# First attention: the relative products of an even and an odd head in different halves of the array, apart from each other

## The diff under test

The two relative products that share a bank are now those of an even and an odd head for one block of queries, instead of two blocks of one head. The even head's product (lower half) stands behind the second maximum of the window, the odd head's (upper half) behind the weighing. The bank's place in the ring, and its copy on ScalarE, move behind the second score. The odd product waits for the even one by a semaphore.

```diff
 # ring_places: the order of the banks of pE (4 in a ring)
-    windows(([(LEAD_REL, 1, lambda g: put("r", g))] if A else [])
-            + [(0, 1, lambda g: put("s", g, 0)), (0, 1, lambda g: put("s", g, 1)),
-               (0, 1, lambda g: put("s", g, 2)), (0, 1, lambda g: put("s", g, 3)),
+    windows([(0, 1, lambda g: put("s", g, 0)), (0, 1, lambda g: put("s", g, 1))]
+            + ([(LEAD_REL, 1, lambda g: put("r", g))] if A else [])
+            + [(0, 1, lambda g: put("s", g, 2)), (0, 1, lambda g: put("s", g, 3)),
                (LEAD_TURN, WIN, lambda g: put("t", g // WIN))])
...
         def of_relative(g):
             u, j = divmod(g, WIN)
-            return u, 2 * (j // 4) + 1 - j % 2, 2 * ((j % 4) // 2)
+            return u, 2 * (j // 4), j % 4
...
         def relative_of(u, h, qb):
-            return WIN * u + 4 * (h // 2) + 2 * (qb // 2) + 1 - h % 2
+            return WIN * u + 4 * (h // 2) + qb
...
                 def load_relative(g):
                     sp.wait_ge(s["rel_out"][g % 4], 16 * (g // 4 + 1))
                     if g >= BIASES:
-                        u, h, qb = of_relative(g - BIASES)
-                        sp.wait_ge(s["max_free"], reduced(u, h, qb + 1))
+                        sp.wait_ge(s["max_free"], reduced(*of_relative(g - BIASES)))
...
-                def relative(g):
-                    u, h, qb = of_relative(g)
-                    row = 64 * (h % 2)
-                    if g % WIN == 0:
-                        pe.wait_ge(s["qs_in"][u % BODY], 96 * (u // BODY + 1))
-                    wait(pe, s["pe_free"], at_ring["r", g] - RING + 1)
-                    for k in range(2):
+                def relative(k):
+                    def step(g):
+                        u, h, qb = of_relative(g)
+                        row = 64 * k
+                        if k == 0:
+                            if g % WIN == 0:
+                                pe.wait_ge(s["qs_in"][u % BODY], 96 * (u // BODY + 1))
+                            wait(pe, s["pe_free"], at_ring["r", g] - RING + 1)
+                        else:
+                            pe.wait_ge(s["rel_even"], g + 1)
                         last = nc.tensor.matmul(pE[:, at_ring["r", g] % RING, k * NREL2:(k + 1) * NREL2],
-                                                qs[row:row + K2, u % BODY, h // 2, (qb + k) * P:(qb + k + 1) * P],
+                                                qs[row:row + K2, u % BODY, h // 2, qb * P:(qb + 1) * P],
                                                 rel[row:row + K2, :], start=True, stop=True)
-                    last.then_inc(s["pe_full"], 1)
+                        last.then_inc(s["pe_full" if k == 1 else "rel_even"], 1)
+                    return step
...
 # TensorE's order
-                windows(([(LEAD_REL, 1, relative)] if A else [])
-                        + [(0, 1, scores(0)), (LEAD_MAX, 1, maximum(1, 0)), (0, 1, scores(1)), (LEAD_MAX, 1, maximum(1, 1))]
-                        + ([(0, 1, near_scores(0)), (0, 1, near_scores(1))] if A else [])
+                windows([(0, 1, scores(0)), (LEAD_MAX, 1, maximum(1, 0)), (0, 1, scores(1)), (LEAD_MAX, 1, maximum(1, 1))]
+                        + ([(LEAD_REL, 1, relative(0)), (0, 1, near_scores(0)), (0, 1, near_scores(1))] if A else [])
                         + [(-1, 1, weigh(slice(0, HALF) if A else slice(0, HALF // 2), A))]
+                        + ([(LEAD_REL, 1, relative(1))] if A else [])
                         + [(0, 1, scores(2)), (LEAD_MAX, 1, maximum(0, 0)), (0, 1, scores(3)), (LEAD_MAX, 1, maximum(0, 1))]
...
 # VectorE: the block of the bias tile
-... in1=bias[:, r % BIASES, qb % 2, lo:lo + len(blocks) * P],
+... in1=bias[:, r % BIASES, h % 2, lo:lo + len(blocks) * P],
...
 # ScalarE's order
-                windows(([(LEAD_REL, 1, copy_relative)] if A else [])
-                        + [(0, 1, exp(0)), (0, 1, exp(1))]
-                        + ([(-WIN, WIN, copy_out), (0, 1, exp(2))] if A else [(0, 1, exp(2)), (-WIN, WIN, copy_out)])
+                windows([(0, 1, exp(0)), (0, 1, exp(1))]
+                        + ([(LEAD_REL, 1, copy_relative), (-WIN, WIN, copy_out), (0, 1, exp(2))] if A else [(0, 1, exp(2)), (-WIN, WIN, copy_out)])
                         + [(0, 1, exp(3)), (LEAD_TURN, WIN, copy_max)])
```

More of the change, by code:

```diff
@@ L578, in attend @@
     if A:
-        names, rings = names + " far_max tail_ready band_ready", dict(rings, rel_out=4, bias_in=BIASES)
+        names, rings = names + " rel_even far_max tail_ready band_ready", dict(rings, rel_out=4, bias_in=BIASES)
     s, give_back = semaphores(nc, names, **rings)
@@ L890, in maximum @@
                         nc.vector.tensor_tensor_reduce(out=near[:, u % BANDS, h, qb, lo:lo + len(blocks) * P],
-                                                       in0=second[:, far:HALF], in1=bias[:, r % BIASES, qb % 2, lo:lo + len(blocks) * P],
+                                                       in0=second[:, far:HALF], in1=bias[:, r % BIASES, h % 2, lo:lo + len(blocks) * P],
                                                        scale=1.0, scalar=-3.0e38, op0=ALU.add, op1=ALU.max,
```

## The computation

```python
# x: (8, 1024, 256) float32; 16 heads of 16, 4 groups of keys and values; layernorm before each block
def attention_a(x, Wq, Wk, Wv, Wo, E):            # the first attention, where the change acts
    q, k, v = heads(x @ Wq.T) * 0.25, groups(x @ Wk.T), groups(x @ Wv.T)   # 4 heads share a group
    scores = einsum('bhqd,bhkd->bhqk', q, k)
    dist = clip(pos[None, :] - pos[:, None], -127, 127) + 127
    scores = scores + einsum('bhqd,kqd->bhqk', q, E[dist])                 # relative positions
    return einsum('bhqk,bhkd->bhqd', softmax(scores), v) -> (b, q, h*d) @ Wo.T

x = x + attention_a(layernorm(x));  x = x + ffn(layernorm(x))   # ffn: 32 experts, top 1
x = x + attention_b(layernorm(x));  x = x + ffn(layernorm(x))   # attention_b: 16 heads, biases, no relative term
```

## Where the time went without the edit

| what | before |
|---|---|
| median of three runs | 4719.45 us (4719.28 to 4721.83) |
| the profiled execution, its span | 4735.39 us, 4733.7 us |
| TensorE busy, share of the span | 4273.1 us, 90% |
| VectorE busy | 3331.0 us, 70% |
| ScalarE busy | 2962.5 us, 63% |
| relative products | 1,024, first at 219.4 us, last at 2016.5 us |
| their copies by ScalarE | 302.6 us, 512 of 592 ns |

### Its profile

The page is one execution under the profiler, slowest core; times in us unless marked ns, Lnnn a source line. Parts: engine busy times, 40 slices in busy tenths (PEclk is TensorE's granted clock), DMA queues, the critical chain, the costliest instruction groups (busy, mean ns, idle before and its releaser), DMA issues. The chain is left out here.

```text
span 4733.7 us, 85687 instructions
## 1 busy us (share of the span) xinstructions
PE 4273.1 (90%) x30186; PEld 2259.5 (48%) x30186; DVE 3331.0 (70%) x7282; ACT 2962.5 (63%) x5602; POOL 1234.0 (26%) x1568
## 2 busy tenths in 40 slices
PE   7699999999999999978697978999999999975991
PEld 4355555555555555537465543333333333355661
DVE  5477777777777777737223669999999999945223
ACT  3257777777777777755112427888888888854110
POOL 0044444444444444416101321000000000025005
PEclk9889999999999999988798979999999999987996
DMA  6788888888888888836454862222222222233555
GB/s 186 215 275 268 266 270 272 266 270 264 272 271 269 268 267 266 268 110 209 142 181 131 296 191 50 67 70 71 63 68 70 64 66 69 52 133 115 168 179 153
DMA packets 597662, 846.56 MB, mean 179 GB/s; under 512 B 67895, under 2 KB 477487, under 8 KB 597272
## 3 DMA queue, kind: packets, MB, share of 16 engines
q1 hardware_dynamic: 582776, 805.84, 56.2%
q0 software_dynamic: 12288, 32.80, 2.3%
q10 hardware_dynamic: 2208, 2.90, 0.3%
HBM read 466.57 MB, written 375.41 MB: 178 GB/s over the span
## 5 line engine op out<-in xcount | busy, mean ns | idle before, releaser
L958 ACT ACTIVATE Aa_probs<-Aa_pE 128x512 f32<-128x512 f32 x2048 | 1120.3, 604 | 446.3 <-PE Aa_pE L776 400.9
L880 DVE TENSOR_REDUCE Ba_nm<-Ba_pM 128x1 f32<-128x1024 f32 x1024 | 1236.7, 1222 | 77.9 <-PE Ba_pM L799 70.4
L958 ACT ACTIVATE Ba_probs<-Ba_pE 128x512 f32<-128x512 f32 x2048 | 1112.4, 596 | 162.9 <-PE Ba_pE L753 44.6
L883 DVE TENSOR_REDUCE Aa_mpart<-Aa_pM 128x1 f32<-128x512 f32 x1024 | 704.8, 688 | 399.2 <-PE Aa_pM L811 388.3
L811 PE MATMUL Aa_pM<-attend_k,attend_q 62*128 62x512 f32 (+3 forms) x2688 | 839.6, 397 | 3.0 <-DVE Aa_mpart L890 1.5
L799 PE MATMUL Ba_pM<-attend_k,attend_q 62*128 62x512 f32 x2048 | 759.7, 452 | 23.1 <-DMA attend_q<-q_parts 19.6
L753 PE MATMUL Ba_pE<-attend_q,attend_k 64*128 64x512 f32 x2048 | 749.5, 445 | 0.0
L839 PE MATMUL Ba_pO<-Ba_probs,Ba_vals 128*32 128x256 f32 x8192 | 656.1, 392 | 40.4 <-ACT Ba_probs L958 40.4
L761 PE MATMUL Aa_pE<-attend_q,attend_k 64*128 64x512 f32 (+3 forms) x2048 | 648.8, 376 | 5.1 <-DMA attend_q<-maxima 3.7
L761 PEld LDWEIGHTS Aa_pE<-attend_q,attend_k 64*128 64x128 f32 x2048 | 336.4, 184 | 510.1 <-ACT Aa_probs L958 491.2
L839 PE MATMUL Aa_pO<-Aa_probs,Aa_vals 128*32 128x512 f32 x4096 | 546.3, 605 | 9.4 <-ACT Aa_probs L958 6.9
(11 more groups left out here) (243 smaller groups left out, 4781.7 us busy)
## 6 DMA issues: line engine op xcount, KB each, us to landing
Aa_bias<-relative_rows SPq DMA_DIRECT2D x512, 384.0 KB, 5.8
relative_rows<-Aa_relsb SPq DMA_DIRECT2D x512, 382.0 KB, 5.6
attend_q<-q_parts SPq DMA_DIRECT2D x768, 64.0 KB, 2.9
attend_k<-ka_parts SPq DMA_DIRECT2D x186, 128.0 KB, 5.9
attend_k<-kb_parts SPq DMA_DIRECT2D x186, 128.0 KB, 4.5
q_parts<-Ap_parts SPq DMA_DIRECT2D x32, 512.0 KB, 3.1
attended<-Aa_osb SPq DMA_DIRECT2D x64, 256.0 KB, 6.3
vb<-Bp_vs SPq DMA_DIRECT2D x32, 512.0 KB, 3.7
```

Of the source, the lines that this page charges most:

```text
L880: nc.vector.reduce_max(nm[:, u % 2, at:at + 1], both, AX.X, negate=True).then_inc(s["max_free"], 1)
L883: nc.vector.reduce_max(mpart[:, u % 2, at, 0:1], first, AX.X).then_inc(s["max_free"], 1)
L958: nc.scalar.activation(probs[:, g % 2, HEADS[n], :], pE[:, at_ring["s", g, n] % RING, :], ACT.Exp).then_inc(s["pe_free"], 1)
```

## Timing with the edit

New time over old: 1.008, so slower.

The changed kernel takes 4758.85 us (median of 4 runs, 4757.85 to 4760.89) against 4720.64 us (4 runs, 4719.28 to 4722.44) of the kernel before: ratio 1.008, 95% interval 1.0064 to 1.0096. It is slower by 38 us.

What follows compares the result with a forecast made beforehand. TensorE was taken as the first attention's limit, busy 399 of 400 us; 54 us gained in 320 windows with transposes, less 25 lost in 192 without, gave 29 us less: 4,690 us, range 4,640 to 4,745.

Steps and rivals of the forecast that it cites:

- The loop: 192 windows without transposes: last exponential, weighing 1.07, odd product 0.15, copy and two exponentials 1.64, hand-overs 0.3: 3.2 us.
- some 3.05 now: Windows without transposes: their present duration in us before the change, set against 3.2 us after it.
- the two engine sums of 2.7 us: Windows without transposes: ScalarE's five operations at 0.55 us, and TensorE's 0.96 + 1.07 + 0.66, each 2.7 us.
- A loss of 0.13 us: Each of 192 windows without transposes slows by this through the new order on ScalarE: 25 us in all.
- half of 0.30: Relative pair costs about 0.30 us a window in the first attention; about half was expected to stay, with the odd product.
- 54 us in the windows with transposes: Gain in 320 windows, five of eight, where TensorE sets the pace: 0.17 us each.
- The even product: Moved behind the second maximum, which uses the other half of the array; expected to be hidden.
- the odd one: Odd product behind the weighing, ahead of a score in its own half; about half of 0.30 us expected to stay.
- ScalarE's wait for transposes: Windows with transposes: the moved copy fills a gap where ScalarE waited, 262 us in 1,200.
- The way to the other side: Copy behind the weighing delays the last exponential in all 512 windows, 0.08 us each: 4,760 us; slower overall had chance 0.29.

## Afterwards

### Why the prediction was wrong

The change made the kernel slower by 38 us, where 29 us less was forecast (4,690 us, range to 4,745). The main cause: ScalarE's copy of the relative products was moved behind the weighing, and with it into a closed loop (weighing, odd product, copy, two exponentials, next weighing). Of the 16 intervals from one weighing's start to the next in two units, 5 hold no transposes; four of them rose from 2.74 to about 3.04 us and the one at a unit's end from 2.89 to 3.62, 63 us in 32 pairs of units, while the other 11 gained 27. With the move alone, without the split into halves, the kernel took 4759.25 us, as much as the whole change; with the split alone 4734.38; and with the copy cut from 0.58 to 0.19 us the changed kernel took 4720.19 us, 39 us less, while the same cut in the kernel before was worth nothing (4724.19). Whether the copy's later place would cost as much with the odd product made earlier stays open.

Point by point:

- **The loop was forecast, its price was not.** The prediction named this loop and gave it 3.2 us; it measured 3.04 to 3.13. But it set against it "some 3.05 now" for the windows without transposes, which is 0.3 us more than the two engine sums of 2.7 us that it gives. Those intervals took 2.73 to 2.81 us before: next to nothing came on top of the sums. A loss of 0.13 us was forecast and 0.31 measured, 40 us over 128 intervals. This is the step that failed first: the present pace of the windows without transposes was taken from sums, and the window looked at in the timeline had six transposes in each half (the view ended within the second six and shows five). The prices used, 0.13 lost and 0.17 gained in a window, are also not those of its own figures: 3.2 less 3.05 is 0.15, and so is half of 0.30; with these it would have come to 19 us less instead of 29.
- **The unit's end was left out.** Once in a unit ScalarE also copies the unit's output, between the relative copy and the third exponential. Every second unit ends without transposes, and there both copies stand in the loop: 2.89 became 3.62 us, 0.73 us each, 23 us in 32 times. Where a unit ends with transposes, the interval rose too, from 4.07 to 4.16 us.
- **The gain was half of the forecast, and the two products were judged the wrong way round.** Forecast were 54 us in the windows with transposes, 0.17 us each; the 11 intervals gained 0.85 us together, 27 us in 32 times. Seven of them gained 0.11 to 0.16 us and one 0.06, the two with transposes in one of their windows alone gained nothing, and the one at a unit's end lost 0.08. The even product was to be hidden beside the second maximum, the odd one to keep half of the pair's price, 0.15 us. The odd one cost nothing: the part behind the weighing, up to the transposes, lasted as long with it after as without it before (in all such intervals within 0.01 us). The even one kept a price: in six of the intervals the part ahead of the weighing that holds it, two scores and two maxima between two groups of transposes, lasted 0.74 to 0.85 us, against 0.86 to 0.97 with the pair before, and against 0.66 to 0.71 with no relative product in it (pair moved behind the weighing, without the split). In the window traced after, it started only when ScalarE had given back its bank, and ended behind the maximum beside it.

In these lines of the changed kernel's timeline the part with the even product lasts from 1014.39 to 1015.24, 0.85 us; the even product waits 0.24 us for ScalarE and ends at 1015.31, the maximum beside it, of 1014.73, at 1015.12. The part with the odd product lasts from 1017.04 to 1017.70, 0.66 us, as the like part without one lasted before (1002.75 to 1003.41); the odd product's neighbour in the same half, the next score, starts 0.22 us behind it, and still a maximum in the other half is the last to start, at 1017.38:

```profile
1014.39 0.32 PE L761 MATMUL Aa_pE<-attend_q,attend_k 64*128 64x128 f32 x1
...
1014.73 0.39 PE L811 MATMUL Aa_pM<-attend_k,attend_q 62*128 62x512 f32 x1
1014.92 0.18 PEld L829 LDWEIGHTS Aa_pE<-relative_parts,attend_q 48*128 48x128 f32 x1 [0.24 <-ACT Aa_probs L964]
1014.93 0.38 PE L829 MATMUL Aa_pE<-relative_parts,attend_q 48*128 48x254 f32 x1
...
1015.24 0.87 PE L776 MATMUL Aa_pE<-identF,Aa_near 128*128 128x128 f32 x6
...
1017.04 0.38 PE L829 MATMUL Aa_pE<-relative_parts,attend_q 48*128 48x254 f32 x1
...
1017.26 0.34 PE L761 MATMUL Aa_pE<-attend_q,attend_k 64*128 64x128 f32 x2
...
1017.38 0.39 PE L811 MATMUL Aa_pM<-attend_k,attend_q 62*128 62x512 f32 x1
...
1017.70 0.87 PE L776 MATMUL Aa_pE<-identF,Aa_near 128*128 128x128 f32 x6
```

- **Halves by themselves brought nothing.** With the split at the old place the intervals with transposes took 43.22 us against 43.03 before. What gain there is came with the move: with the pair of one head behind the weighing they took 41.58, and with the split added 42.18. ScalarE's wait for transposes, which the prediction counted on filling, did fall, from 262 to 122 us in 1,200. How much of the gain comes from that was not tried.
- **The way to the other side** (the copy delays the last exponential in all 512 windows, 0.08 us each) was priced at 4,760 us. Its cause is near the measured one, since the copy does delay the exponentials, but that the time came out there is chance: the sum is another, a loss of 63 us in 5 of 16 intervals and a gain of 27 in the other 11.

TensorE was busy 399 of 400 us before, and yet the loss came from the order on ScalarE, whose share was 302: in a stage whose windows differ, an engine with a quarter of its time free can hold the pace of some of them. Moving the odd product ahead of the weighing did not mend it: that took 4856.85 us, since, by the trace, the weighing then waited for a second loop, over VectorE's reduction, the second maximum and both products in turn (3.20 us).

### What to carry to other kernels

Before a step is moved behind another, write down each closed loop through the engines' orders and semaphores and add up its durations, for every kind of window and for the one in which a unit ends; what an engine does besides may cost nothing until it stands inside the loop, as this copy did. Take the present pace of each kind from the starts of one recurring instruction, not from sums of busy time. To test whether an operation lies in the loop, shorten it by the same amount in both kernels: here 0.39 us were worth 39 us in one and nothing in the other.

### What the runs showed of the hardware

The halves of the array do not keep a common order. In the kernel before, the program lists both relative products, a score and then a maximum. In the window whose first relative product started at 999.99, the maximum, in the other half, started at 1000.00, ahead of the second relative product and the score (timeline):

```profile
1000.00 0.50 PE L811 MATMUL Aa_pM<-attend_k,attend_q 62*128 62x512 f32 x1
1000.21 0.28 PE L824 MATMUL Aa_pE<-relative_parts,attend_q 48*128 48x254 f32 x1
1000.33 0.52 PE L761 MATMUL Aa_pE<-attend_q,attend_k 64*128 64x128 f32 x2
```

So a pair in one half could already be hidden in part before the change, and the split had less to win than it seemed. The Trainium skill says in "TensorE: Matmul & The Clock Gate", section "Step-by-step: what each phase is for", that products stay in program order and only weight loads are pulled ahead; this trace differs, and the measurement decides. The Trainium skill's page "TensorEngine Tiling (Array Packing)", section "Key Properties", says that different tiles can run in parallel; with that the trace agrees (starts at 999.99 and 1000.00).

It mattered in which half a product stood. With the pair of one head behind the weighing, where two scores (cut short by the transposed blocks) run in the upper half and two maxima in the lower, the part up to the transposes took 0.67 to 0.72 us with the pair of an odd head, in the scores' half, the same as with no product there before; with the pair of an even head, in the maxima's half, it took 0.90 against 0.66 (four intervals of each).
